# Causal masks moved from TensorE matmuls to VectorE multiplications, and one product moved a step later

## The chip, the cores and the metric

The kernel runs on 1 core of one Trainium2 chip. The core has TensorE (PE, with its weight loads shown apart as PEld), VectorE (DVE), ScalarE (ACT), GpSimd (POOL) and SyncE (SP), each with its own queue that is worked off in program order; they meet only through semaphores. The metric is device microseconds (us) for the whole program, as the median of the timed runs: 2013.51 us before (three runs, 2012.9 to 2017.65).

## The reference, cut to what matters

The program is a two-layer model over 16 sequences of 512 tokens with 128 features. Layer 0 adds to its normalized input a global attention, then a local attention, and a mixture of experts; layer 1 adds full attention and a second mixture of experts. The change touches the global attention of layer 0 alone:

```
q = split_heads(x @ wq, H)                 # 16 heads of 8 features
k, v = ...                                 # 4 key-value heads, repeated 4 times each
q, k = (qk_norm(rope(q)), qk_norm(rope(k)))
scores = einsum('bhqd,bhkd->bhqk', q, k) / sqrt(8)
scores = where(i >= j, scores, -1e30)      # causal mask
out    = softmax(scores) @ v
```

The local attention has the same form with a band of 32 tokens as its mask.

## The kernel before, in words

**Rounds.** The program is a software pipeline: round `k` has a segment A and then a segment B, and in it sequence `k` is in its first stage, `k-1` in its second, `k-2` in its third. Segment A of round `k` does the global attention of sequence `k`, beside the second expert matmuls and the heads of the local attention of `k-1`, and the projections and routing of layer 1 of `k-2`. Segment B does the local attention of `k-1`, the expert matmuls of `k`, and the layer-1 attention of `k-2`. All three sequences are there in the 14 rounds 2 to 15; round 0 has only the first and round 1 the first two. Every engine's program is written out by hand: each has its own `segment_a`, a loop over 40 steps `i`, and the order inside it is the order of its queue.

**Units and blocks.** The global attention is cut in 128x128 tiles: `qt` is the tile of queries, `kt` that of keys (`kt <= qt`), and a unit is one (`qt`, `g`, `kt`) for one of the 4 key-value heads `g`, with 4 query heads side by side, so 128 keys by 512 columns. `GLOBAL_UNITS` lists the 40 units, `qt` outermost, then `kt`, then `g`. The block of query tile q ends at unit `ENDS[q]` = 3, 11, 23, 39; its last four units are the diagonal ones (`kt == qt`): units 0 to 3, 8 to 11, 20 to 23 and 36 to 39. I call these four groups diagonal 0, 1, 2 and 3.

**One unit.** At every even step `i` TensorE writes the scores of units `i+2` and `i+3` into two banks of a ring of four (`scores_g`, L1485 on, with the matmul on L1482). For a diagonal unit it first puts the mask into each bank by a matmul of the identity with `masks16` (L1478: 0 or -30000, f16, 512 columns) and lets the scores add to it. ScalarE takes the exponential of a bank and writes it to `probs` in SBUF as f32 (`exps`, L649), which frees the bank. Four exponentials later TensorE multiplies them with the values (`values_products`, L1498, eight matmul instructions) and sums all `kt` of a block in one bank, `obank`. These products stand in TensorE's program at step `i` with `g == 0`, right after the scores of that step: those of units `i-4` to `i-1`.

**The end of a block.** After the last product of block q ScalarE copies `obank` to `oparts` (`oparts_copy`, step `ENDS[q]+1`), TensorE transposes it (`turn_sums`, `+3`, L1520), VectorE divides by the sums (`divide`, `+4`, L1126 and L1127), TensorE turns it back (`turn_out`, `+6`, L1527), VectorE copies it (`oT_copy`, `+7`, L1132) and TensorE projects it (`project_out`, `+9`, L1534). The last block's products come behind the loop, after the first two of four `hidden_shared` matmul groups (L1439).

**VectorE in segment A.** Before the change it holds nothing of the masks. Its work by step: 0 `attended_l` (L1119); 1 `combine` and `l1_moments` (L1092, L913 to L1140); 3 `place_tokens` (L1047 to L1062); 7 `divide`; 8 `l1_norm` (L1147); 9 `rope_turn` and `rope_add` (L972 to L983); 10 `oT_copy`; 11 `y_copy` (L1080), for which the expert matmuls of TensorE's step 13 wait; 12 `rope_lengths` and `rope_roots` (L987 to L1001); 15 and 17 `rope_stack` (L1007 to L1012), for which `turn_heads` (L1547) at steps 19 and 21 waits; 19 and 21 two `pick`s; 22 `y_copy`; 23 `l1_counts`; 25 `gate_weights`; 26 and 30 `l1_rotate` (L1166, L1168); 32 `l1_slots`; 36 `tiles_low` (L1035); 38 `layer_moments` (L913); then `y_copy` and `divide`. `l1_norm` is what TensorE's transpose of step 10 (L1540) reads, and `l1_logits` (L1588, step 12) follows from that. None of the early steps of this list waits for the exponentials of the round.

**ScalarE at the start of segment A.** Its last work of segment B is the GELU of the last expert tile; the exponentials use another table, which is loaded in between.

Of the kernel before, what the change touches and what calls it, by code (L numbers as in the profile page):

```python
# [9 lines left out]
ALU = mybir.AluOpType  # L10
# [3 lines left out]
P = 128  # L14
SEQS, LEN, D = 16, 512, 128
T = LEN // P
TOKENS = SEQS * LEN
H, KVH = 16, 4
HD = D // H
J = H // KVH  # L20
# [152 lines left out]
def global_unit(s, i):  # L173
    return UNITS_G * s + UNITS_L * max(0, s - 1) + i
# [9 lines left out]
def program(nc, a, out, seqs=SEQS, dbg=None):  # L184

    ctx = ExitStack()
    with ctx, nc.allow_non_contiguous_dma("weights are laid out once"):
# [18 lines left out]
        def const(name):  # L206
            return consts[:, CONST[name][0]:CONST[name][1]]
# [165 lines left out]
        def has(s):  # L373
            return 0 <= s < seqs
# [30 lines left out]
        filled = Signal("filled", None)  # L405
        evac = Signal("evac", None)
        pv = Signal("pv", UNITS_G + UNITS_L)
        oparts_sb = Signal("oparts_sb", BLOCKS_G + BLOCKS_L)
        osummed = Signal("osummed", BLOCKS_G + BLOCKS_L)
        otoks = Signal("otoks", BLOCKS_G + BLOCKS_L)  # L410
# [224 lines left out]
        def _(act):  # L635
# [55 lines left out]
            def segment_a(k):  # L691
                s, m, l = k, k - 1, k - 2
                if has(s):
                    exps_g(s, 0)
                    exps_g(s, 1)
                for i in range(UNITS_G):
                    if has(s):
                        if i % 2 == 0 and i + 2 < UNITS_G:
                            exps_g(s, i + 2)
                            exps_g(s, i + 3)  # L700
                        if i == 1:
                            act.wait_ge(gate_in.sem, gate_in.at(s, 1))
                            gate_exp.inc(nc.scalar.activation(gd[:, 1, :], gd[:, 0, :], ACT.Exp))
                        for q in range(T - 1):
                            if i == ENDS[q] + 1:
                                oparts_copy(global_block(s, q), P, global_unit(s, ENDS[q]))
                    if has(s) and i == A_RANKS:
                        copy_out(("ranks", s, 0), rank0[:, :, :].rearrange("p t e -> p (t e)"), 0, (T + 1) * E)
                    if has(m) and i == A_TURN_Y2:
                        act.wait_ge(xs_low.sem, xs_low.at(m, 4))  # L710
                        if has(s):
                            act.wait_ge(xn_lo.sem, xn_lo.at(s, 1))
                        copy_out(("y2T", m, 0), y2T[:, :], 0, LEN)
                    if has(m) and i == A_PROJECT_L:
                        if has(m + 1):

                            act.wait_ge(stacked_g.sem, stacked_g.at(m + 1, 2))
                        projected("proj_l", m, 0, QK, copied_l)
                        projected("proj_l", m, 1, QK, copied_l)
                        b = full("proj_l", m, 2)  # L720
                        evac.inc(nc.scalar.activation(V_l[:, :, :, 0:HD], b[:, 0:BLOCKS_L * 32].rearrange("p (b g d) -> p b g d", g=KVH, d=HD), ACT.Copy))
                    if has(l) and i == A_TURN_L1:
                        copy_out(("xn1T", l, 0), xn1T[:, :], 0, LEN)
                    if has(l) and i == A_LOGITS:
                        copy_out(("logits", l, 0), l_raw[:, :, :].rearrange("p t e -> p (t e)"), 0, T * E)
                    if has(l) and i == A_VALUES:
                        copy_out(("v1", l, 0), v1[:, :, :].rearrange("p t d -> p (t d)"), 0, LEN)
                    if has(m) and i in A_HEADS:
                        h = A_HEADS.index(i)
                        heads_copy("heads_l", m, 2 * h, QKT_l)  # L730
                        heads_copy("heads_l", m, 2 * h + 1, QKT_l)
                    if has(l) and i in A_ROT:
                        j = A_ROT.index(i)
                        for h in range(2):
                            copy_out(("rot", l, 2 * j + h), rot[:, j, h, :], 0, LEN)
                    if has(l) and i == A_L_RANKS:
                        act.wait_ge(l_entries.sem, l_entries.at(l, 0))
                        copy_out(("l_ranks", l, 0), rank[:, :, :].rearrange("p t e -> p (t e)"), 0, T * E)
                        act.wait_ge(l_gate_in.sem, l_gate_in.at(l, 1))
                        l_gate_exp.inc(nc.scalar.activation(gd1[:, 1, :], gd1[:, 0, :], ACT.Exp))  # L740
                    if has(s) and i == A_CWT:
                        b = full("cwT", s, 0)
                        evac.inc(nc.scalar.activation(cwT[:, :], b[0:E + 1, :], ACT.Copy))
                    if has(s) and i == A_TILES:
                        act.wait_ge(xn_lo.sem, xn_lo.at(s, 1))
                        tiles_copy(s, 0)
                if has(s):
                    gelu_shared(s, 0)
                    gelu_shared(s, 1)
                    oparts_copy(global_block(s, T - 1), P, global_unit(s, ENDS[T - 1]))  # L750
                    gelu_shared(s, 2)
                    gelu_shared(s, 3)
                    for n in GROUPS[0]:
                        gelu_tile(s, n)
# [86 lines left out]
        def _(v):  # L841
# [3 lines left out]
            def setup(ins):  # L845
                step[0] += 1
                ins.then_inc(setup_dve, 1)
                v.wait_ge(setup_dve, step[0])

            setup(nc.vector.tensor_copy(ident16[:, :], ident))  # L850
            setup(nc.vector.tensor_copy(masks16[:, 0, :], const("negcausal")))
            setup(nc.vector.tensor_copy(masks16[:, 1, :], const("negband")))
            setup(nc.vector.memset(lift[:, :], LIFT))
            for V in (V_g, V_l):
# [266 lines left out]
            def divide(n, nq):  # L1121
# [5 lines left out]
                otoks.inc(nc.vector.tensor_tensor(otok[0:nq, k, :, :].rearrange("p (g j) d -> p j g d", g=KVH), o[:, :, :, 0:HD],  # L1127
                                                  rden[0:nq, k, :, :].unsqueeze(3).to_broadcast([nq, J, KVH, HD]), ALU.mult))

            def oT_copy(n, q0, nq):  # L1130
                v.wait_ge(oturn.sem, n + 1)
                oT_sb.inc(nc.vector.tensor_copy(oT[:, q0:q0 + nq], misc[:, q0:q0 + nq]))  # L1132
# [77 lines left out]

            def segment_a(k):
                s, m, l = k, k - 1, k - 2
                for i in range(UNITS_G):
                    if has(s):
                        for q in range(T - 1):
                            if i == ENDS[q] + 4:
                                divide(global_block(s, q), P)
                            if i == ENDS[q] + 7:
                                oT_copy(global_block(s, q), q * P, P)
                    if has(l) and i == 0:  # L1220
                        attended_l(l)
# [159 lines left out]
        def _(pe):  # L1381
# [22 lines left out]
            def evacuated(*use):  # L1404
                pe.wait_ge(evac.sem, use_of[use] + 1)
# [78 lines left out]

            def scores_g(s, i):  # L1485
                qt, g, kt = GLOBAL_UNITS[i]
                scores("g", s, i, QKT_g, g, kt * P, qt * P, P, (0, 0) if kt == qt else None)

            def scores_l(s, i):
                b, g = LOCAL_UNITS[i]  # L1490
# [2 lines left out]

            def values_products(last, unit, nq, V, vblk, first, stop):

                evacuated(*last)
                for g in range(KVH):
                    pv.inc(nc.tensor.matmul(obank[VROWS * g:VROWS * (g + 1), 0:J * nq], V[:, vblk, g, :],  # L1498
                                            probs[:, (unit + g) % (3 * KVH), 0:J * nq], start=first, stop=stop))

            def values_g(s, i):
                qt, _, kt = GLOBAL_UNITS[i]
                if kt == 0:
                    pe.wait_ge(oparts_sb.sem, global_block(s, qt))
                if i == 0:
                    pe.wait_ge(values_sb.sem, values_sb.at(s, 1))
                values_products(("g", s, i + KVH - 1), global_unit(s, i), P, V_g, kt, kt == 0, kt == qt)

            def values_l(s, b):
                pe.wait_ge(oparts_sb.sem, local_block(s, b, seqs))  # L1510
# [117 lines left out]
            def segment_a(k):  # L1628
# [4 lines left out]
                for i, (qt, g, kt) in enumerate(GLOBAL_UNITS):  # L1633
                    if has(s):
                        if i % 2 == 0 and i + 2 < UNITS_G:
                            scores_g(s, i + 2)
                        if g == 0 and i:
                            values_g(s, i - KVH)
                        for q in range(T - 1):
                            if i == ENDS[q] + 3:  # L1640
                                turn_sums(global_block(s, q), P)
                            if i == ENDS[q] + 6:
                                turn_out(global_block(s, q), q * P, P)
                            if i == ENDS[q] + 9:
                                if q == 0 and has(l):
                                    pe.wait_ge(attn_l_used.sem, attn_l_used.at(l, 1))
                                project_out(q, wo_g, global_block(s, q) + 1)
# [186 lines left out]
```

## Time and profile before

| | |
|---|---|
| median of the timed runs | 2013.51 us (2012.9 to 2017.65) |
| the profiled execution | 2011.5 us |
| its span, first to last instruction | 2009.7 us |
| mean granted TensorE clock | 0.961 of full speed |
| busy share of the span | PE 87%, ACT 65%, PEld 56%, DVE 55%, POOL 27% |
| masks of the global attention on PE | 256 matmuls of 128x512, 78.2 us busy |
| masks of the local attention on PE | 384 matmuls, 320 of them 128x384 with 78.5 us busy |

Busy is the time in which an engine executes an instruction. The span is read best round by round: a round lasts some 112.6 us, and the rows below are those of segment A of round 8, which runs from 928.5 us to about 985 us. In a row of the timeline the first number is the start in us from the start of the span, the second the time to the end of the last of the merged instructions, so two starts side by side give the spacing, which is shorter than the duration where instructions overlap. The number in brackets is the idle time of the engine before the row, and behind it what ended that.

### The profile page before, as it was taken

To read this page: it belongs to the slowest core of one execution; us is meant where nothing else is said; L and a number is where in the kernel's file an instruction comes from. 1 tells how busy PE (TensorE), PEld (TensorE's weight loads), DVE (VectorE), ACT (ScalarE), POOL (GpSimd) and SP (SyncE) were. 2 spreads that over 40 slices of the span, in tenths; PEclk is the share of its full clock that TensorE was granted. 3 is DMA by queue.
4 is the path that set the end of the run, shared out by engine and by line. 5 is a ranking of instruction groups with operands and counts; after the bars stand their busy time and mean duration, and the time that the engine had idled before them with its cause. 6 is when DMAs were issued, how large, how long until landed. Compare 5 with 4: busy or idle time off the path is not lost.

```text
span 2009.7 us, 41290 instructions
## 1 busy us (share of the span) xinstructions
PE 1741.1 (87%) x13574; PEld 1126.5 (56%) x13574; DVE 1106.2 (55%) x4381; ACT 1311.6 (65%) x2521; POOL 540.7 (27%) x548
## 2 busy tenths in 40 slices
PE   0689898999999898999989898999989898998652
PEld 0265656656565656656565655656565655656342
DVE  3454555656556665656556565656556565635432
ACT  1557676767767676767767676776767676764420
POOL 0201224232131324232131324232131324230354
PEclk9999999999999999999999999999999999999866
DMA  6101010101001010101101010101101010100312
GB/s 172 36 12 46 23 51 22 52 21 45 27 21 48 28 51 22 53 21 38 34 22 48 27 51 22 53 21 33 37 22 50 27 47 21 52 16 27 88 27 21
DMA packets 119025, 77.18 MB, mean 38 GB/s; under 512 B 18001, under 2 KB 111642, under 8 KB 118810
## 3 DMA queue, kind: packets, MB, share of 16 engines
q1 hardware_dynamic: 103722, 55.58, 9.7%
q0 software_dynamic: 15104, 18.97, 3.6%
q8 instruction: 122, 2.00, 0.4%
q14 instruction: 77, 0.63, 0.1%
HBM read 40.89 MB, written 35.73 MB: 38 GB/s over the span
## 4 chain that ended last, share of the span: by engine, by line
PE 75%; ACT 11%; issue 6%; DVE 4%; DMA 1%; POOL 1%; SPq 1%; POOLq 0%; ACTq 0%; DVEq 0%
PE bank L1498 11%; PE bank L1429 10%; PE bank L1449 9%; PE bank L1482 6%; PE bank L1478 5%; ACT probs L649 4%; PE bank L1520 4%; PE bank L1462 3%; PE bank L1599 3%; PE bank L1426 3%; PE bank L1439 2%; PE bank L1534 2%; PE bank L1612 2%; PE bank L1547 2%; PE bank L1527 2%
## 5 line engine op out<-in xcount | busy, mean ns | idle before, releaser
L649 ACT ACTIVATE probs<-bank,lift 128x512 f32<-128x512 f32 (+2 forms) x1024 | 589.4, 638 | 143.5 <-PE bank L1482 140.2
L563 POOL TENSOR_TENSOR small<-small,consts 128x4 f32<-128x4 f32 x64 | 65.6, 1025 | 1113.5 <-DVE small L937 441.1
L1449 PE MATMUL bank<-w,hid 128*128 x1920 | 255.6, 279 | 0.3 <-DVE acc L1114 0.3
L1449 PEld LDWEIGHTS bank<-w,hid 128*128 128x128 f32 x1920 | 231.3, 192 | 33.0 <-issue 32.9
L1429 PE MATMUL bank<-xsT_hi,w_parts 128*128 128x128 f16 x1920 | 219.7, 224 | 0.4
L675 ACT ACTIVATE hid<-bank 128x512 f32<-128x512 f32 x240 | 142.6, 601 | 111.3 <-PE bank L1429 110.9
L1429 PEld LDWEIGHTS bank<-xsT_hi,w_parts 128*128 x1920 | 173.1, 98 | 42.7 <-issue 3.9
L1429 PE MATMUL bank<-xsT_lo,w_parts 128*128 128x128 f16 x960 | 193.0, 221 | 0.0
L1498 PE MATMUL bank<-probs,V_g 128*32 128x512 f32 x1280 | 172.2, 610 | 0.0
L1478 PE MATMUL bank<-masks,ident 128*128 128x384 f16 (+2 forms) x640 | 165.5, 340 | 5.7 <-ACT probs L649 3.5
L572 POOL DMA_INDIRECT xs_d<-xn,slotn x128 | 141.8, 1108 | 44.4 <-issue 44.4
L583 POOL DMA_INDIRECT yg<-y_d,slotn x128 | 137.3, 1073 | 38.1 <-issue 37.9
L1126 DVE RECIPROCAL rden<-bank 96x16 f32<-96x16 f32 (+2 forms) x160 | 40.3, 252 | 191.5 <-PE bank L1520 190.8
L1520 PE MATMUL bank<-consts,oparts 128*96 128x128 f32 (+2 forms) x640 | 106.3, 291 | 38.6 <-ACT oparts L661 36.8
L1482 PE MATMUL bank<-QKT_g 32*128 32x512 f16 x640 | 124.8, 389 | 14.8 <-ACT QKT_l L689 11.9
L592 POOL DMA_INDIRECT slot_d<-entry,slot x128 | 127.5, 996 | 37.1 <-issue 37.1
L1035 DVE TENSOR_TENSOR xsT_lo<-turned,xsT_hi 128x512 f16<-128x512 f32 x64 | 42.2, 659 | 156.1 <-ACT turned L671 156.1
L1132 DVE COPY oT<-bank 128x96 f32<-128x96 f32 (+2 forms) x160 | 41.9, 262 | 116.9 <-PE bank L1527 84.2
L1520 PEld LDWEIGHTS bank<-consts,oparts 128*96 128x96 f32 (+2 forms) x640 | 67.2, 133 | 67.5 <-issue 61.6
L1426 PE MATMUL bank<-delta,bias 128*128 128x512 f16 x240 | 93.2, 389 | 7.6 <-DVE xsT_lo L1035 7.6
L1429 PEld LDWEIGHTS bank<-xsT_lo,w_parts 128*128 x960 | 95.3, 99 | 0.0
L1482 PEld LDWEIGHTS bank<-QKT_g 32*128 32x128 f16 x640 | 30.1, 91 | 114.7 <-issue 56.2
(250 smaller groups left out, 3395.7 us busy)
## 6 DMA issues: line engine op xcount, KB each, us to landing
xs<-xs_d SPq DMA_DIRECT2D x16, 960.0 KB, 5.4
y_d<-yo SPq DMA_DIRECT2D x48, 256.0 KB
x<-x_dram SPq DMA_DIRECT2D x16, 256.0 KB, 2.8
xn_d<-xn SPq DMA_DIRECT2D x16, 256.0 KB, 2.8
out_dram<-out_sb SPq DMA_DIRECT2D x16, 256.0 KB, 2.3
y_d<-yo SPq DMA_DIRECT2D x16, 192.0 KB
hid<-in_L_ffn_w_dram SPq DMA_DIRECT2D x1, 2048.0 KB
xs_d<-xn,slotn POOLq DMA_INDIRECT x128
```

What stands on the lines that cost most here:

```text
L572: g_scattered.inc(nc.gpsimd.indirect_dma_start(xs_d, bass.IndirectOffsetOnAxis(ap=slotn[:, s % 2, k * T + t:k * T + t + 1], axis=0), xn[:, ...
L583: y_gathered.inc(nc.gpsimd.indirect_dma_start(yg[:, k, t, :], None, y_d, bass.IndirectOffsetOnAxis(ap=slotn[:, s % 2, k * T + t:k * T + t ...
L592: l_scattered.inc(nc.gpsimd.indirect_dma_start(slot_d, bass.IndirectOffsetOnAxis(ap=slot[:, k, t:t + 1], axis=0), entry[:, k, t, :], None, ...
L649: evac.inc(nc.scalar.activation(probs[:, unit % (3 * KVH), 0:n], b[:, 0:n], ACT.Exp, bias=lift[:, 0:1], scale=ATT_SCALE))
L675: evac.inc(nc.scalar.activation(hid[:, hid_slot(n), :], b[:, :], ACT.Gelu, scale=1.0 / W1_SCALE))
L1426: nc.tensor.matmul(b[:, :], bias[:, bass.ds(at[n], P)], delta[:, :], start=True, stop=False)
L1429: ins = nc.tensor.matmul(b[:, c * P:(c + 1) * P], w[:, bass.ds(at[n] * HC + c * P, P)], xh[:, g % 2, k * P:(k + 1) * P], start=False, stop ...
L1449: ins = nc.tensor.matmul(ybank[:, k * P:(k + 1) * P], hid[:, hid_slot(n), c * P:(c + 1) * P], w2[:, bass.ds(at[n] * HC + c * P, P)], start ...
L1478: nc.tensor.matmul(dst[d], ident16[:, :], masks16[:, m, at0:at0 + nq].unsqueeze(1).to_broadcast([P, J, nq]), start=True, stop=False)
L1482: filled.inc(nc.tensor.matmul(dst[d], QKT[rows, J, k_off:k_off + P], QKT[rows, 0:J, q0:q0 + nq], start=not mask, stop=True))
L1498: pv.inc(nc.tensor.matmul(obank[VROWS * g:VROWS * (g + 1), 0:J * nq], V[:, vblk, g, :], probs[:, (unit + g) % (3 * KVH), 0:J * nq], start= ...
L1520: ins = nc.tensor.transpose(misc[0:nq, j * P:(j + 1) * P], oparts[:, n % 2, j * nq:(j + 1) * nq], ident)
```

## The change: what it does

The mask of the global attention's diagonal units is no longer added on TensorE: `scores_g` passes no mask. `masks16[:, 0]` is made into 1 and 0 instead of 0 and -30000, and VectorE multiplies the exponentials of each diagonal unit with it, in place in `probs`, f32 by f16 broadcast over the four heads, 128x512 (`mask_unit`). It stands first in VectorE's step `i` of the unit `i`, and waits for the exponential of that unit. TensorE waits for the four multiplications of a diagonal before its products. Those products stand one step later than before (step `ENDS[q]+2`, behind what step `ENDS[q]+1` holds), and so do `oparts_copy`, `turn_sums`, `divide`, `turn_out`, `oT_copy` and `project_out` of blocks 0 to 2. The masks of the local attention remain as they are.

```diff
--- before.py
+++ after.py
@@ -405,6 +405,7 @@
         filled = Signal("filled", None)
         evac = Signal("evac", None)
         pv = Signal("pv", UNITS_G + UNITS_L)
+        masked = Signal("masked", T * KVH)
         oparts_sb = Signal("oparts_sb", BLOCKS_G + BLOCKS_L)
         osummed = Signal("osummed", BLOCKS_G + BLOCKS_L)
         otoks = Signal("otoks", BLOCKS_G + BLOCKS_L)
@@ -702,7 +703,7 @@
                             act.wait_ge(gate_in.sem, gate_in.at(s, 1))
                             gate_exp.inc(nc.scalar.activation(gd[:, 1, :], gd[:, 0, :], ACT.Exp))
                         for q in range(T - 1):
-                            if i == ENDS[q] + 1:
+                            if i == ENDS[q] + 2:
                                 oparts_copy(global_block(s, q), P, global_unit(s, ENDS[q]))
                     if has(s) and i == A_RANKS:
                         copy_out(("ranks", s, 0), rank0[:, :, :].rearrange("p t e -> p (t e)"), 0, (T + 1) * E)
@@ -848,7 +849,7 @@
                 v.wait_ge(setup_dve, step[0])
 
             setup(nc.vector.tensor_copy(ident16[:, :], ident))
-            setup(nc.vector.tensor_copy(masks16[:, 0, :], const("negcausal")))
+            setup(nc.vector.tensor_scalar(masks16[:, 0, :], const("negcausal"), 0.0, None, ALU.is_ge))
             setup(nc.vector.tensor_copy(masks16[:, 1, :], const("negband")))
             setup(nc.vector.memset(lift[:, :], LIFT))
             for V in (V_g, V_l):
@@ -1127,6 +1128,12 @@
                 otoks.inc(nc.vector.tensor_tensor(otok[0:nq, k, :, :].rearrange("p (g j) d -> p j g d", g=KVH), o[:, :, :, 0:HD],
                                                   rden[0:nq, k, :, :].unsqueeze(3).to_broadcast([nq, J, KVH, HD]), ALU.mult))
 
+            def mask_unit(s, i):
+
+                evacuated("g", s, i)
+                pr = probs[:, global_unit(s, i) % (3 * KVH), :].rearrange("p (j n) -> p j n", j=J)
+                masked.inc(nc.vector.tensor_tensor(pr, pr, masks16[:, 0, :].unsqueeze(1).to_broadcast([P, J, P]), ALU.mult))
+
             def oT_copy(n, q0, nq):
                 v.wait_ge(oturn.sem, n + 1)
                 oT_sb.inc(nc.vector.tensor_copy(oT[:, q0:q0 + nq], misc[:, q0:q0 + nq]))
@@ -1210,12 +1217,14 @@
 
             def segment_a(k):
                 s, m, l = k, k - 1, k - 2
-                for i in range(UNITS_G):
+                for i, (qt, g, kt) in enumerate(GLOBAL_UNITS):
                     if has(s):
+                        if kt == qt:
+                            mask_unit(s, i)
                         for q in range(T - 1):
-                            if i == ENDS[q] + 4:
+                            if i == ENDS[q] + 5:
                                 divide(global_block(s, q), P)
-                            if i == ENDS[q] + 7:
+                            if i == ENDS[q] + 8:
                                 oT_copy(global_block(s, q), q * P, P)
                     if has(l) and i == 0:
                         attended_l(l)
@@ -1484,7 +1493,7 @@
 
             def scores_g(s, i):
                 qt, g, kt = GLOBAL_UNITS[i]
-                scores("g", s, i, QKT_g, g, kt * P, qt * P, P, (0, 0) if kt == qt else None)
+                scores("g", s, i, QKT_g, g, kt * P, qt * P, P, None)
 
             def scores_l(s, i):
                 b, g = LOCAL_UNITS[i]
@@ -1493,7 +1502,8 @@
 
             def values_products(last, unit, nq, V, vblk, first, stop):
 
-                evacuated(*last)
+                if last:
+                    evacuated(*last)
                 for g in range(KVH):
                     pv.inc(nc.tensor.matmul(obank[VROWS * g:VROWS * (g + 1), 0:J * nq], V[:, vblk, g, :],
                                             probs[:, (unit + g) % (3 * KVH), 0:J * nq], start=first, stop=stop))
@@ -1504,7 +1514,9 @@
                     pe.wait_ge(oparts_sb.sem, global_block(s, qt))
                 if i == 0:
                     pe.wait_ge(values_sb.sem, values_sb.at(s, 1))
-                values_products(("g", s, i + KVH - 1), global_unit(s, i), P, V_g, kt, kt == 0, kt == qt)
+                if kt == qt:
+                    pe.wait_ge(masked.sem, masked.at(s, KVH * (qt + 1)))
+                values_products(None if kt == qt else ("g", s, i + KVH - 1), global_unit(s, i), P, V_g, kt, kt == 0, kt == qt)
 
             def values_l(s, b):
                 pe.wait_ge(oparts_sb.sem, local_block(s, b, seqs))
@@ -1634,14 +1646,16 @@
                     if has(s):
                         if i % 2 == 0 and i + 2 < UNITS_G:
                             scores_g(s, i + 2)
-                        if g == 0 and i:
+                        if g == 0 and i and kt:
                             values_g(s, i - KVH)
+                        if g == 1 and i > 1 and kt == 0:
+                            values_g(s, i - KVH - 1)
                         for q in range(T - 1):
-                            if i == ENDS[q] + 3:
+                            if i == ENDS[q] + 4:
                                 turn_sums(global_block(s, q), P)
-                            if i == ENDS[q] + 6:
+                            if i == ENDS[q] + 7:
                                 turn_out(global_block(s, q), q * P, P)
-                            if i == ENDS[q] + 9:
+                            if i == ENDS[q] + 10:
                                 if q == 0 and has(l):
                                     pe.wait_ge(attn_l_used.sem, attn_l_used.at(l, 1))
                                 project_out(q, wo_g, global_block(s, q) + 1)
```

## Rows read from the trace of the kernel before

**Rows 1.** The page, chain that ended last: share of the span by engine.

```profile
PE 75%; ACT 11%; issue 6%; DVE 4%; DMA 1%; POOL 1%; SPq 1%; POOLq 0%; ACTq 0%; DVEq 0%
```

**Rows 2.** Windows: length; busy us (count) of PE, PEld, DVE, ACT, POOL; clock; DMA.

```profile
928.50:944.40 15.90, 15.60 (x111) 9.69 (x109) 8.80 (x42) 13.11 (x25) 6.23 (x6) 1.00 0.05 15
944.40:957.90 13.50, 13.50 (x115) 8.84 (x115) 11.16 (x45) 9.55 (x18) 3.93 (x4) 1.00 0.40 118
```

**Rows 3.** Chain of waits through segment A of round 8: start, us, what.

```profile
929.56 0.76 issue
930.61 2.43 ACT probs L649 x4
...
938.76 0.43 PE bank L1478 x2
...
970.97 0.43 PE bank L1478 x2
```

**Rows 4.** Groups by form: line, shapes, count, busy us, mean ns, idle before.

```profile
L649 ACT ACTIVATE probs<-bank,lift 128x512 f32<-128x512 f32 x640 | 402.4, 692 | 100.7 <-PE bank L1482 100.5
...
L1478 PE MATMUL bank<-masks,ident 128*128 128x512 f16 x256 | 78.2, 388 | 3.9 <-ACT probs L649 3.0 <-ACT QKT_g L689 0.9
...
L1166 DVE TENSOR_TENSOR rot<-rot,consts 128x512 f32<-128x512 f32 x64 | 42.7, 687 | 27.3 <-ACT rot L665 27.0
...
L983 DVE TENSOR_TENSOR t<-t 128x640 f32<-128x640 f32 x32 | 26.3, 821 | 0.6
...
L1035 DVE TENSOR_TENSOR xsT_lo<-turned,xsT_hi 128x384 f16<-128x384 f32 x16 | 8.9, 558 | 24.2 <-ACT turned L671 24.2
```

**Rows 5.** Timeline of PE in segment A of round 8.

```profile
936.60 1.07 PE L1498 MATMUL bank<-probs,V_g 128*32 128x512 f32 x8
937.60 1.16 PE L1449 MATMUL bank<-w,hid 128*128 x8
938.59 0.59 PE L1478 MATMUL bank<-masks,ident 128*128 128x512 f16 x2
...
946.54 1.14 PE L1449 MATMUL bank<-w,hid 128*128 x8
947.62 0.39 PE L1482 MATMUL bank<-QKT_g 32*128 32x512 f16 x2
```

**Rows 6.** Timeline of DVE, from the end of round 7 on.

```profile
925.59 0.68 DVE L1119 TENSOR_TENSOR acc<-acc,bank 128x512 f32<-128x512 f32 x1
...
934.90 0.17 DVE L1047 TENSOR_SCALAR padded<-rank 128x8 int32<-128x8 f32 x1 [4.33 <-ACT rank L665]
...
940.13 0.26 DVE L1126 RECIPROCAL rden<-bank 128x16 f32<-128x16 f32 x1 [2.12 <-PE bank L1520]
...
940.63 1.10 DVE L1147 TENSOR_SCALAR xn<-xl,mv,small 128x128 f32<-128x128 f32 x4
941.65 0.48 DVE L972 TENSOR_TENSOR t<-qkv,consts 128x320 f32<-128x320 f32 x1
...
944.46 0.68 DVE L1080 COPY yo<-bank 128x512 f32<-128x512 f32 x1
945.06 0.81 DVE L987 TENSOR_REDUCE msum<-qn 128x80 f32<-128x640 f32 x1
...
949.18 0.26 DVE L1126 RECIPROCAL rden<-bank 128x16 f32<-128x16 f32 x1
...
974.10 0.69 DVE L1035 TENSOR_TENSOR xsT_lo<-turned,xsT_hi 128x512 f16<-128x512 f32 x1 [2.56 <-ACT turned L671]
974.71 0.87 DVE L913 BATCH_NORM_STATS2 stats<-x 128x6 f32<-128x128 f32 x4
```

**Rows 7.** PE at the end of segment A: the last block's products.

```profile
977.90 1.06 PE L1498 MATMUL bank<-probs,V_g 128*32 128x512 f32 x8
```

**Rows 8.** Windows of 5 us late in segment B of round 7.

```profile
905.00:910.00 5.00, 1.81 (x14) 1.39 (x14) 1.65 (x4) 2.76 (x6) 2.78 (x3) 0.96 0.19 53
910.00:915.00 5.00, 4.69 (x36) 3.83 (x35) 2.16 (x7) 2.96 (x5) 0.00 (x0) 0.70 0.00 0
```

## The prediction, written before the result was known

> **What bounds the kernel now.** I read the shares of the chain that ended last first: TensorE holds 75% of it, ScalarE 11%, VectorE 4% [rows 1]. Removing TensorE work should therefore pay, where that work is on the chain. Next the windows: from 928.5 to 944.4 us TensorE is busy 15.60 of 15.90 us and VectorE 8.80, from 944.4 to 957.9 TensorE 13.50 of 13.50 and VectorE 11.16 of 13.50 [rows 2]. So VectorE, at 55% over the span, is at 83% in just the stretch where it is to get more work. The chain through this round shows which masks count: at the start of segment A it runs through a pause of ScalarE (0.76 us, part of the change of table) and the first four exponentials, 930.61 for 2.43 us, not through the first four masks; the other mask pairs are on it, at 0.43 us each [rows 3]. Last the timeline of VectorE, because its queue order decides when the masks are ready [rows 6].
>
> **What the removed matmuls give.** There are 256 of 388 ns, 78.2 us busy [rows 4], which is 8 pairs in each of 16 rounds. The two pairs of diagonal 0 are covered by ScalarE: nothing. The other six are worth 0.43 us each on the chain [rows 3], 2.6 us a round, 41 us in all if nothing comes in their place.
>
> **What a mask costs on VectorE.** The trace has no such operation. The nearest is L1166, f32 times f32 in place, 128x512: 687 ns; two independent ones start 0.60 us apart, as y_copy and the reduction behind it do (944.46 to 945.06). Bounds are the 128x384 form at 558 ns and the 128x640 form at 821 ns [rows 4, 6], so a spacing of 0.47 to 0.73. I take 0.60, and 0.69 to the end of the last. 256 of them are 154 us more of VectorE, 9.6 us a round, all of it in segment A.
>
> **Where they stand: diagonal 0.** Before, VectorE starts attended_l at 925.59 and has finished it, combine and l1_moments when it starts to idle at 934.90 - 4.33 = 930.57: 4.98 us, done while TensorE still works on segment B. Now mask 0 stands ahead of them and waits for exponential 0, which ends at 930.61 + 0.69 = 931.30 [rows 3, 4]. Everything behind it in the queue is held: about 5.7 us of VectorE time are lost. Then come mask 0, attended_l, mask 1, combine and moments, masks 2 and 3: 931.35 + 4.98 + 3 x 0.60 + 0.69 = 938.8. TensorE now wants the products at step 5, behind the expert matmuls of step 4: before, products and these together ran from 936.60 to 938.59, so it wants them at 936.60 + 0.99 = 937.6 [rows 5]. It waits 1.2 us.
>
> **Diagonal 1, the dearest.** Behind mask 3 VectorE has place_tokens: from 934.90 to the idle before 940.13, 3.11 us. Then mask 8, divide (0.50), l1_norm (1.02), mask 9, rope_turn with rope_add (941.65 to 944.26: 2.61), mask 10, mask 11 [rows 6]. None waits for anything else, exponentials 8 to 11 being done by then. 938.73 + 3.11 + 3 x 0.60 + 0.50 + 1.02 + 2.61 + 0.69 = 948.5. TensorE's logits before step 13 ended at 946.54 [rows 5]; without the products (1.00) and the projection (0.42), now behind, without two mask pairs (0.86) and with the 1.2 us above, it gets there at 945.5. A transpose of l1_norm's result stops it for 0.5 us on the way, which is part of the same wait. From 948.5 it has products 1.00, projection 0.42 and the expert matmuls 1.08 and reaches the next scores at 951.0, against 947.62: 3.4 us late, both savings included. (y_copy, wanted by these expert matmuls, ends at about 949.4, in time.)
>
> **Diagonals 2 and 3.** VectorE goes on without a gap: oT_copy 0.20, y_copy 0.60, lengths and roots 4.12 (945.06 to 949.18), rope_stack 1.85, and only then the divide of block 1, whose result TensorE's turn_out of step 18 wants. That is 949.35 + 4.12 + 1.85 + 0.50 = 955.8, against about 955.3 when I shift TensorE's step 18 by its delay: 0.4 us more. The second stack, the first pick, masks 20 and 21, the second pick, mask 22, y_copy, mask 23 end at about 963.6, just before TensorE wants them (964.2, behind the rotation matmuls of step 24). The two pairs of diagonal 2 save 0.86: 2.9 us late. Diagonal 3 saves 0.86 more: 2.1 late. At the end tiles_low (974.10, now 2.5 later) is followed by mask 37, mask 38, layer_moments (1.88) and mask 39: 976.6 + 0.61 + 0.60 + 0.60 + 1.88 + 0.69 = 981.0, where TensorE wants the last products at 977.90 + 2.1 = 980.0 [rows 6, 7]. One more wait of 1.0: 3.1 us late at the end of segment A.
>
> **Is it made good later?** Segment B starts from the last block's output and keeps its order, so it shifts as a whole. VectorE then idles in front of exponential 0 again, so no debt is carried on, and none is paid. The scatter of tokens on GpSimd starts 3.8 us later, as place_tokens does (938.73 against 934.90), but its tiles are wanted only at step 34. SyncE's stores move by the same few us, with TensorE's next use of their buffers further off.
>
> **The sum.** 14 full rounds x 3.1 = 43.4. Round 1 has no layer-1 work: no wait at diagonal 0, but its lighter TensorE reaches diagonal 1 early and waits for the same rope work; I estimate +2.2. Round 0 has neither: -1.0. Together +44.6 us on the profiled execution's own 2011.5 us, span 2009.7 with 1.8 around it, so 2056; this execution lies 2.0 below the median of 2013.51, to which I add the same: 2058.
>
> The ends: with a mask at 0.47 the eight up to mask 11 come 1.0 us sooner and the last ones 0.4, some 1.4 less a round: +25. With 0.73 it is 1.4 more: +64. If a removed pair gave nothing because ScalarE's exponentials, not TensorE, carried those steps, up to 2.6 a round is missing: +81. If it gives the whole 0.53 between the starts of a mask pair and its scores, 0.6 more is saved: +36.
>
> **Rivals.** (1) Faster: VectorE's idle time takes the masks. It has 4.33 and 2.12 us of it around place_tokens [rows 6], against 7.2 for the 12 masks up to the products of diagonal 2. For it: the shares of the chain, and 55% of VectorE. If combine and moments were not held behind mask 0, masks 0 to 3 would be free and TensorE would wait about 1 us at diagonal 1: 1.6 saved a round, 1988. With no wait at all, 2.6 saved: 1972. It decides at VectorE's arrival at mask 11: before 945.4 instead of 948.5 the round is no slower. Against it: the queue is in order, and 5 us stand behind mask 0. (2) The clock: the waits of segment A make the chip lower TensorE's clock in each round. In segment B it did so after a window with TensorE busy only 1.81 of 5 us: the next five ran at 0.70, so 3.0 us at half of 2.4 GHz [rows 8]. The new wait around 945.5 to 948.5 leaves about 2.2 busy of 5. Some 3.4 us at half speed cost 1.7, in 14 rounds 24: 2082, and twice as long a stretch 2106. Against it: shorter gaps elsewhere leave the clock at 1.00 [rows 2]. The Trainium skill (TensorE: Matmul & The Clock Gate, HAM oscillation) warns of this case: waits that return in each round of a loop can make the clock fall in each. By that rule the result would be this rival's; rows 8 show such a fall once a round. (3) The masks cost but the products are not so late: if the wait at diagonal 1 is half, a round loses 1.6, about 2036.
>
> **How the numbers follow.** My forecast 50%, the clock 20%, the milder loss 20%, faster 8%, and 2% for a net of nothing. The range takes in the milder loss down to 2020, and the clock up to 2098. A measurement of this kernel tells about 0.3%, 6 us, from no change: faster 0.08, same 0.03, slower 0.89. Without the rivals the forecast's own range is 2038 to 2078.
>
> **What would show it.** In segment A of a full round: the masks at 0.60 spacing; VectorE idle some 5.7 us before mask 0; TensorE idle before L1498 about 1.2, 3.0, 0 and 1.0 us at the four diagonals, released by VectorE's masks; a round of 115.7 us instead of 112.6; VectorE on the chain with far more than 4%. It is wrong if TensorE does not wait at diagonal 1, or if a round's length changes by less than 1 us, or if the clock of 928 to 958 falls below 1.00.

## The result and the profile after

| | before | after |
|---|---|---|
| median of the timed runs | 2013.2 us (2011.71 to 2017.65, 4 runs) | 2091.5 us (2087.14 to 2096.72, 4 runs) |
| span of the profiled execution | 2009.7 us | 2092.3 us |
| mean granted TensorE clock | 0.961 | 0.934 |

The kernel is slower: 1.0386 times the time before, 95% interval 1.0354 to 1.0418. The forecast was 45 us slower, measured are 78. Here is the page after: busy shares, clock by slice, and the two groups that the change touches.

```profile
PE 1727.5 (83%) x13318; PEld 1129.4 (54%) x13318; DVE 1262.8 (60%) x4637; ACT 1314.5 (63%) x2521; POOL 558.4 (27%) x548
...
PEclk9689999999999999999999999999999999999876
...
L1508 PE MATMUL bank<-probs,V_g 128*32 128x512 f32 x1280 | 189.4, 666 | 61.3 <-DVE probs L1135 61.3
L1135 DVE TENSOR_TENSOR probs<-probs,masks 128x512 f32<-128x512 f32 x256 | 169.8, 686 | 110.1 <-ACT probs L650 108.9
```

The 256 masks last 686 ns each, as the 687 ns of [rows 4] promised. TensorE idles 61.3 us in front of its products, all of it for the masks, where it idled for none before. The shares of the chain that ended last add up to only some 13% of the span on this page, so [rows 1] has no usable answer, and the forecast's sign "VectorE on the chain with far more than 4%" can't be read; the waits take its place. Columns: engine and tile that waited, what released it, total us, times, longest.

```profile
DVE probs L1135 <- ACT probs L650: 108.9, 34, 6.6
PE bank L1508 <- DVE probs L1135: 61.3, 44, 3.0
PE bank L1532 <- ACT oparts L662: 44.4, 49, 1.7
PE bank L1600 <- ACT turned L666: 10.2, 16, 0.7
```

Segment A of round 8 begins 42.4 us later than before. Its windows, to be held against [rows 2] (same columns):

```profile
971.00:986.90 15.90, 13.98 (x103) 9.29 (x101) 12.54 (x49) 13.28 (x26) 3.70 (x4) 1.00 0.02 6
986.90:1000.40 13.50, 10.86 (x77) 7.42 (x78) 12.69 (x44) 6.74 (x13) 7.37 (x6) 0.87 0.25 75
```

TensorE has 1.92 us and 2.64 us of idle time where it had 0.30 and none, and in the second window the clock is 0.87, where it was 1.00. Both show in TensorE's timeline, the first of which rows answer to [rows 5] (start, us to the end, what, and in brackets the idle time before and its releaser):

```profile
981.08 1.06 PE L1508 MATMUL bank<-probs,V_g 128*32 128x512 f32 x8 [0.91 <-DVE probs L1135]
...
987.47 1.06 PE L1600 MATMUL bank<-router,turned 128*128 128x8 f32 x8 [0.63 <-ACT turned L666]
...
990.60 1.81 PE L1508 MATMUL bank<-probs,V_g 128*32 128x512 f32 x8 [2.07 <-DVE probs L1135]
...
1007.46 1.07 PE L1508 MATMUL bank<-probs,V_g 128*32 128x512 f32 x8
...
1009.47 0.63 PE L1532 MATMUL bank<-consts,oparts 128*128 128x128 f32 x4 [0.62 <-ACT oparts L662]
...
1025.35 1.06 PE L1508 MATMUL bank<-probs,V_g 128*32 128x512 f32 x8 [1.43 <-DVE probs L1135]
```

The products of diagonals 0, 1, 2 and 3 wait 0.91, 2.07, 0 and 1.43 us. Those of diagonal 1 then take 1.81 us instead of 1.06: they run at 1.2 GHz, and over these 5 us the clock is 0.66 (a window of the same columns):

```profile
990.50:995.50 5.00, 4.90 (x25) 2.97 (x26) 4.56 (x17) 1.15 (x2) 3.78 (x5) 0.66 0.33 105
```

VectorE's timeline, against [rows 6]:

```profile
973.75 0.69 DVE L1135 TENSOR_TENSOR probs<-probs,masks 128x512 f32<-128x512 f32 x1 [5.64 <-ACT probs L650]
974.35 0.68 DVE L1120 TENSOR_TENSOR acc<-acc,bank 128x512 f32<-128x512 f32 x1
974.95 0.68 DVE L1135 TENSOR_TENSOR probs<-probs,masks 128x512 f32<-128x512 f32 x1
...
979.65 1.29 DVE L1135 TENSOR_TENSOR probs<-probs,masks 128x512 f32<-128x512 f32 x2
...
989.26 1.29 DVE L1135 TENSOR_TENSOR probs<-probs,masks 128x512 f32<-128x512 f32 x2
```

It idles 5.64 us with `attended_l` and all behind it ready but queued behind mask 0. A mask is followed 0.60 us later by the next instruction (973.75 to 974.35), and mask 11 ends at 990.55.

### The profile page after: what moved, and what is told of

It is laid out like the page before. It is cut to its first block and busy times, and to the rows that moved or that the text cites. A ratio compares the mean times of both kernels' runs of the same rounds, so it can differ in the third digit from the quotient of the medians.

```text
span 2092.3 us, 41062 instructions
## 1 busy us (share of the span) xinstructions
PE 1727.5 (83%) x13318; PEld 1129.4 (54%) x13318; DVE 1262.8 (60%) x4637; ACT 1314.5 (63%) x2521; POOL 558.4 (27%) x548
## 5 line engine op out<-in xcount | busy, mean ns | idle before, releaser
L564 POOL TENSOR_TENSOR small<-small,consts 128x4 f32<-128x4 f32 x64 | 76.3, 1192 | 1229.5 <-DVE small L938 472.2
L1458 PEld LDWEIGHTS bank<-w,hid 128*128 128x128 f32 x1920 | 245.2, 202 | 49.6 <-issue 49.5
L1458 PE MATMUL bank<-w,hid 128*128 x1920 | 270.4, 290 | 0.3 <-DVE acc L1115 0.3
L1508 PE MATMUL bank<-probs,V_g 128*32 128x512 f32 x1280 | 189.4, 666 | 61.3 <-DVE probs L1135 61.3
L1135 DVE TENSOR_TENSOR probs<-probs,masks 128x512 f32<-128x512 f32 x256 | 169.8, 686 | 110.1 <-ACT probs L650 108.9
L573 POOL DMA_INDIRECT xs_d<-xn,slotn x128 | 149.3, 1166 | 44.4 <-issue 44.4
L662 ACT ACTIVATE oparts<-bank 128x384 f32<-128x384 f32 (+2 forms) x160 | 81.7, 511 | 123.1 <-PE bank L1508 122.4
L1532 PE MATMUL bank<-consts,oparts 128*96 128x128 f32 (+2 forms) x640 | 105.3, 290 | 46.2 <-ACT oparts L662 44.4
L1532 PEld LDWEIGHTS bank<-consts,oparts 128*96 128x96 f32 (+2 forms) x640 | 69.5, 134 | 69.6 <-issue 63.7
```

The source lines that it names most:

```text
L573: g_scattered.inc(nc.gpsimd.indirect_dma_start(xs_d, bass.IndirectOffsetOnAxis(ap=slotn[:, s % 2, k * T + t:k * T + t + 1], axis=0), xn[:, ...
L1135: masked.inc(nc.vector.tensor_tensor(pr, pr, masks16[:, 0, :].unsqueeze(1).to_broadcast([P, J, P]), ALU.mult))
L1458: ins = nc.tensor.matmul(ybank[:, k * P:(k + 1) * P], hid[:, hid_slot(n), c * P:(c + 1) * P], w2[:, bass.ds(at[n] * HC + c * P, P)], start ...
L1532: ins = nc.tensor.transpose(misc[0:nq, j * P:(j + 1) * P], oparts[:, n % 2, j * nq:(j + 1) * nq], ident)
```

## Where a round's time went

The 13 distances between the diagonal-0 products of rounds 2 to 15, taken from the timelines, average 113.25 us before and 118.31 after (the 112.6 us taken ahead for a round before was a little short). "At 1.2 GHz" is the time per round at the lower clock in the trace's clock records, in brackets the part in segment A. "Masks" are TensorE's waits for VectorE's masks at the four diagonals, averaged over the same 13 rounds.

| kernel | median us | round | at 1.2 GHz | masks |
|---|---|---|---|---|
| before | 2013.2 | 113.25 | 4.73 (0.00) | none |
| after | 2091.5 | 118.31 | 9.19 (5.76) | 0.91, 1.99, 0, 1.11 |
| no_masks | 1974.2 | 110.62 | 4.73 (0.00) | none |
| shift_only | 2053.4 | 116.16 | 7.61 (2.36) | none |
| shift_filler | 2038.5 | 114.85 | 4.20 (0.00) | none |
| filler | 2071.6 | 117.12 | 5.25 (1.05) | 0.91, 0.21, 0, 1.10 |
| order0 | 2074.0 | 116.97 | 8.40 (5.25) | 0, 1.76, 0, 1.09 |
| order1 | 2092.6 | 118.56 | 9.98 (5.49) | 0.91, 0, 0, 1.10 |
| no_shift | 2153.4 | 122.77 | 18.32 (13.33) | 2.00, 2.94, 0.03, 1.10 |
| order_all | 2030.7 | 114.42 | 6.83 (2.10) | none |
| order_noshift | 1996.4 | 112.26 | 6.04 (0.00) | 0, 0.12, 0, 0 |
| order_best | 1981.4 | 111.22 | 5.51 (0.00) | 0, 0.02, 0, 0 |

An estimate of the 5.06 us, from this table and from TensorE's waits in the same 13 rounds: removed matmuls -2.63 (no_masks), mask waits +4.01, the lower clock +2.23 (half of 9.19 - 4.73, as if TensorE had work all that time, so rather too much), waits for ScalarE's copies +1.25 (0.63 at L1600, where there was none before, and 2.67 at L1532 against 2.05), waits for VectorE's divide +0.17 (0.52 at L1539 against 0.35). That is 5.0 of 5.06. In shift_only the clock (1.44), ScalarE's copies (0.67 and 0.62) and the divide (0.09) make 2.8 of 2.91.

## The experiments

Each kernel ran beside the one before on the same chip; that one's median was 2012.04 to 2014.21 us. A ratio is to that median, with its 95% interval in brackets. In the code, `...` stands for lines left out.

**The masks alone (no_masks).** The kernel before, with the global causal masks left out on every engine.

```diff
-  scores("g", s, i, QKT_g, g, kt * P, qt * P, P, (0, 0) if kt == qt else None)
+  scores("g", s, i, QKT_g, g, kt * P, qt * P, P, None)
```

> The kernel before with the causal masks of the global attention left out altogether, on no engine, and no step moved: that part of the computation is missing. It prices the removed matmuls. Theory: 2.6 us a round, 41 us, so about 1972 us. Rival (ScalarE carries these steps): less than 1 us a round, 2000 us or more.

1974.2 us, ratio 0.9798 [0.9774, 0.9823]: 38 us less, 2.63 a round, and the same time at 1.2 GHz. The gain forecast from the chain (41 us) was nearly all there.

**The moved step alone (shift_only).** The kernel before, masks still on TensorE, products and what follows them one step later.

```diff
-                        if g == 0 and i:
+                        if g == 0 and i and kt:
                             values_g(s, i - KVH)
+                        if g == 1 and i > 1 and kt == 0:
+                            values_g(s, i - KVH - 1)
...
-                            if i == ENDS[q] + 3:
+                            if i == ENDS[q] + 4:
                                 turn_sums(global_block(s, q), P)
...
```

> The kernel before with one part of the change alone: the products of a diagonal block and all that follows them (copy, transposes, divide, projection) one step later, masks still on TensorE. Theory (queue order of VectorE and the clock make the 5.0 us a round): near nothing, about +0.6 us a round from a later copy of block 2, so 2013 to 2025 us. Rival (the later products themselves are the loss): most of the 78 us, 2060 or more.

2053.4 us, ratio 1.0195 [1.0175, 1.0215]: missed. The moved step costs 41 us with no mask on VectorE, though its expectation gave it 12 at most. Its timeline in round 8, and two windows, the first of round 4 and the second of the same place in round 8 (columns as in [rows 2]):

```profile
967.32 1.06 PE L1588 MATMUL bank<-router,turned 128*128 128x8 f32 x8 [0.68 <-ACT turned L665]
968.31 1.06 PE L1498 MATMUL bank<-probs,V_g 128*32 128x512 f32 x8
...
986.54 0.63 PE L1520 MATMUL bank<-consts,oparts 128*128 128x128 f32 x4 [0.62 <-ACT oparts L661]
```

```profile
500.00:507.00 7.00, 6.25 (x37) 3.52 (x34) 6.62 (x21) 4.36 (x9) 5.49 (x5) 0.76 0.27 85
964.80:971.80 7.00, 6.25 (x48) 3.99 (x45) 6.62 (x22) 5.12 (x11) 5.48 (x5) 1.00 0.27 87
```

The products of diagonal 1 used to stand ahead of `l1_logits` and to cover ScalarE's copy of `turned`; now TensorE waits 0.68 us for that copy. A like wait of 0.62 us comes at L1520. And in 10 of the rounds 2 to 15 the clock falls right there: at the same place of the round TensorE is busy 6.25 of 7.00 us both times, with the clock at 0.76 in round 4 and at 1.00 in round 8.

**Is the clock a cause or only seen? (filler, shift_filler).** Unused matmuls of 256 columns: 16 in the after kernel ahead of the wait at diagonal 1, and in shift_only 6 ahead of `l1_logits`.

```diff
+                if qt == 1 and kt == qt:
+                    if has(s - 2):
+                        pe.wait_ge(attn_l_used.sem, attn_l_used.at(s - 2, 1))
+                    for _ in range(FILL):
+                        nc.tensor.matmul(abank[:, 0:256], ident16[:, :], delta[:, 0:256], start=True, stop=True)
```

> The changed kernel with 16 unused matmuls of 256 f16 columns into a free bank, some 1.7 us, ahead of TensorE's wait for the masks of diagonal 1; their result is overwritten. They fit inside the 2.07 us wait. Theory with the clock as a part of the loss: the clock stays at 1.00 through segment A, and each round gets 1 to 2 us shorter: 2065 to 2080 us although work was added. Rival (the clock's fall costs nothing beyond the waits): 2092 us or more.

> The kernel before with only the moved step, as in shift_only (2053 us), and 6 unused f16 matmuls of 256 columns (about 0.65 us) ahead of the logits of layer 1, where TensorE waits 0.68 us for ScalarE. Theory (the moved step costs so much because the clock falls in that stretch, the waits themselves being 0.68 and 0.62 us a round): the fall is rarer, 2030 to 2042 us, with the waits' own 1.3 us a round left. Rival (the clock there has another cause, or the loss is not the clock's): 2050 us or more.

filler: 2071.6 us, 1.0286 [1.0267, 1.0306]; shift_filler: 2038.5 us, 1.0129 [1.0101, 1.0157]. Both held. Adding work to TensorE took 20 us off the one and 15 off the other, with no other engine's queue touched: time at 1.2 GHz in segment A fell from 5.76 to 1.05 and from 2.36 to 0.00. In filler's round 8 the clock still fell, for 3.4 us, but on work that nobody needs:

```profile
974.77 1.06 PE L1606 MATMUL bank<-router,turned 128*128 128x8 f32 x8 [0.64 <-ACT turned L667]
975.68 3.52 PE L1522 MATMUL bank<-delta,ident 128*128 128x256 f16 x16
979.13 1.07 PE L1509 MATMUL bank<-probs,V_g 128*32 128x512 f32 x8
```

So the lower clock is a cause. It is worth at least the 20 us that filler won; the +2.23 a round of the estimate above would make it 31.

**Is it the queue order? (order0, order1).** order0: masks 0 to 3 stand behind `combine` and `l1_moments`. order1: masks 8 to 11, `oT_copy(0)` and `y_copy(m, 1)` stand ahead of `rope_turn`.

```diff
-                        if kt == qt:
+                        if kt == qt and qt:
                             mask_unit(s, i)
...
                     if has(s) and i == 3:
+                        for u in range(KVH):
+                            mask_unit(s, u)
                         place_tokens(s)
```

```diff
...
+                    if has(s) and i == 9:
+                        for u in range(8, 12):
+                            mask_unit(s, u)
+                        oT_copy(global_block(s, 0), 0, P)
                     if has(m) and i == 9:
+                        y_copy(m, 1)
                         rope_turn("l", copied_l, m)
                         rope_add()
-                    if has(m) and i == 11:
-                        y_copy(m, 1)
```

> The changed kernel with one thing moved in VectorE's queue: masks 0 to 3 stand behind combine and l1_moments instead of ahead of and between them. Theory (work held behind mask 0 is the first cause): no wait at diagonal 0, place_tokens 3.8 us earlier, some 1.3 to 3 us less a round, 2045 to 2073 us; a wait at diagonal 1 remains because rope_turn still stands between masks 9 and 10. Rival (the amount of VectorE work decides, not its order): no change, 2092 us.

> The changed kernel with another thing moved in VectorE's queue: masks 8 to 11, oT_copy and y_copy stand ahead of rope_turn; masks 0 to 3 stay ahead of combine. Theory: masks ready 2.6 us earlier, the wait at diagonal 1 gone or below 0.5 us, the clock's fall in segment A rarer; rope_stack 0.6 us later than before the move, so turn_heads may wait a little: 2045 to 2070 us. Rival (amount, not order): no change, 2092 us.

order0: 2074.0 us, 1.0302 [1.0274, 1.033], just above what was expected: the wait at diagonal 0 went, that at diagonal 1 hardly. order1: 2092.6 us, 1.041 [1.0392, 1.0428]: missed, no gain at all. Its timeline and waits say why:

```profile
984.77 1.94 PE L1511 MATMUL bank<-probs,V_g 128*32 128x512 f32 x8
...
994.13 0.33 PE L1542 MATMUL bank<-consts,otok 128*128 128x128 f32 x1 [1.25 <-DVE otok L1128]
```

```profile
PE bank L1542 <- DVE otok L1128: 42.3, 29, 4.2
PE bank L1511 <- DVE probs L1135: 31.7, 31, 2.2
```

The products no longer wait, but `turn_out` now waits for the divide of block 1: 42.3 us where the after kernel had 9.3 (L1539). That divide didn't come later. Counted from mask 0 it starts 23.5 us on in the after kernel and 23.7 here, because the same work stands ahead of it in both:

```profile
969.83 0.69 DVE L1135 TENSOR_TENSOR probs<-probs,masks 128x512 f32<-128x512 f32 x1 [5.66 <-ACT probs L650]
...
993.51 0.25 DVE L1127 RECIPROCAL rden<-bank 128x16 f32<-128x16 f32 x1
```

In the after kernel this row stands at 997.21, with mask 0 at 973.75. TensorE only gets there sooner, and now waits there for VectorE, no longer at diagonal 1: the wait has moved on to the next reader of the queue. The products also still run at 1.2 GHz (1.94 us), though the last wait ahead of them was ScalarE's 0.68 us, at 983.57. As in the estimate above, with 2.02 for the masks, 2.22 for the divide, 1.30 for ScalarE's copies and 2.63 for the clock, less 2.63, a round comes to 5.5 us more, and 5.31 were measured.

**The masks at the old steps (no_shift).** The after kernel with products, `divide` and the rest where they were before.

```diff
-                        if g == 0 and i and kt:
+                        if g == 0 and i:
                             values_g(s, i - KVH)
-                        if g == 1 and i > 1 and kt == 0:
-                            values_g(s, i - KVH - 1)
...
```

> The changed kernel with its masks on VectorE, but the products and what follows them at their old steps. Theory (VectorE's queue sets when the masks are ready, so the position of the products only decides how long TensorE waits): 2.2 us at diagonal 0 and over 3 us at diagonal 1 instead of 0.9 and 2.1, the small waits for ScalarE gone, together within 1% of the changed kernel: 2075 to 2110 us. Rival (the moved step makes half of the loss by itself, as it did alone, 41 us): about 2050 us.

2153.4 us, 1.0705 [1.0687, 1.0723]: missed, it is much slower than expected.

```profile
1002.45 1.35 PE L1508 MATMUL bank<-probs,V_g 128*32 128x512 f32 x8 [2.00 <-DVE probs L1135]
...
1013.93 1.94 PE L1508 MATMUL bank<-probs,V_g 128*32 128x512 f32 x8 [2.95 <-DVE probs L1135]
```

The waits at diagonals 0 and 1 grew by 1.09 and 0.95 us, about the time of one step, as expected; but the clock now fell behind both, and 18.32 us of a round ran at 1.2 GHz. Half of the 9.13 more is 4.6 us a round, which the expectation had left out. It is an upper estimate: with the 2.04 of waits, and less ScalarE's 1.25, it would make 5.4 us, and the round is 4.46 longer. So with this VectorE order the moved step saves 62 us, while it costs 41 where the masks are on TensorE.

**VectorE's queue laid out anew (order_all, order_noshift).** order_all is the after kernel with another VectorE order in segment A: masks 0 to 3 behind the moments, 8 to 11 with `oT_copy` and `y_copy` ahead of the rope work, the roots split so that the divide of block 1 comes between them, masks 20 to 23 ahead of the picks, the two picks and `l1_counts` together at step 20, and 36 to 39 around `tiles_low`, ahead of `layer_moments`. order_noshift is the same with products at the steps of before.

```diff
...
                     if has(m) and i == 12:
                         rope_lengths("proj_l", m, None)
-                        rope_roots(3)
+                        rope_roots(1)
+                    if has(s) and i == 13:
+                        divide(global_block(s, 1), P)
+                    if has(m) and i == 14:
+                        rope_roots(2)
...
                     if has(s) and i == 36:
+                        masks(36, 38)
                         tiles_low(s, 0)
+                        masks(38, 40)
```

> The changed kernel, products still one step later, with VectorE's queue laid out anew: masks 0 to 3 behind l1_moments; 8 to 11, oT_copy and y_copy ahead of rope_turn; 20 to 23 ahead of the first pick; 36 to 39 ahead of layer_moments; divide of block 1 between the root steps. Theory: no waits for masks. What is left is the moved step (+41 us) and the removed matmuls (-39 us): 2005 to 2025 us. Rival (154 us more of VectorE work stop it anyway): above 2050 us.

> The same order of VectorE's queue, and the products at their old steps. Theory: masks ready about when the products want them, at most 1 us of waits a round: 1975 to 2000 us, below the kernel before. Rival: the masks of diagonals 1 and 2 come too late without the extra step, 2013 us or more.

order_all: 2030.7 us, 1.0105 [1.0082, 1.0128], missed: 6 us above what was expected; the wait shown next, which the expectation didn't have, costs it 1.17 us a round. order_noshift: 1996.4 us, 0.9925 [0.9908, 0.9941], held: the masks on VectorE, all 256, and the kernel is faster than before. What TensorE still had to wait for, where it did not before, is the stacks, pushed back by the masks:

```profile
947.57 0.73 PE L1571 MATMUL bank<-ident,stack 128*128 128x128 f16 x10 [0.99 <-DVE stack L1013]
```

**One more move (order_best).** order_noshift with the first half of `rope_turn` ahead of the divide of block 0, at step 5.

```diff
...
+                    if has(m) and i == 5:
+                        rope_turn("l", copied_l, m, [0])
...
                         y_copy(m, 1)
-                        rope_turn("l", copied_l, m)
+                        rope_turn("l", copied_l, m, [1])
```

> order_noshift (1996 us) with the first half of rope_turn moved ahead of the divide of block 0, into 1.68 us in which VectorE idles. Theory: rope_stack 0.9 us earlier, TensorE's wait of 0.99 us at turn_heads nearly gone, 1980 to 1990 us. Rival (the next wait takes its place, or divide of block 0 gets late): 1996 us.

1981.4 us (1980.53 to 1987.67), ratio 0.9841 [0.9818, 0.9864], held. It beats both kernels: 32 us under the one before, 110 under the one after. The stack wait is gone from the full rounds (0.02 us each), and the waits for masks come to 1.1 us over the whole program:

```profile
PE bank L1522 <- DVE probs L1135: 1.1, 4, 0.4
...
942.46 0.73 PE L1573 MATMUL bank<-ident,stack 128*128 128x128 f16 x10
```

## Where the prediction was right and where it failed

**Held: what the masks cost and what the matmuls give.** 0.60 us spacing and 0.69 to the end, as taken. The removal was put at 41 us, and no_masks measures 38.

**Held: the queue as the mechanism.** Aligned by the 42.4 us, the products of diagonal 0 start at 938.68 (forecast 938.8), mask 11 ends at 948.15 (948.5), the products of diagonal 2 start at 965.06 (964.2). That the order of VectorE's queue is what makes the masks dear is shown by two pairs that differ in it alone: 2091.5 against 2030.7 us (after, order_all) and 2153.4 against 1996.4 (no_shift, order_noshift). The new order moves more than the masks, and no run has it with the masks on TensorE. By the waits for VectorE it would have saved little there: at L1527 they are 0.35 us a round before.

**Held in sum, not one by one: the waits.** 0.91, 1.99, 0 and 1.11 us on average against 1.2, 3.0, 0 and 1.0. The wait at diagonal 1 is in two pieces: 0.63 us are spent a little earlier, at L1600 on ScalarE, so 2.62 together. The 0.4 us at `turn_out(1)` came as no wait in round 8 and as 0.17 on average, but 0.62 us more came at L1532, on ScalarE, which the forecast has nowhere. All in all some 5.4 us against 5.6, which would have made a round 2.8 longer where the forecast said 3.1.

**Misjudged: the moved step.** The text gave the masks all of the loss at diagonal 1, and of the moved step it followed VectorE's part and the projection. What the products had hidden, ScalarE's copies of `turned` and `oparts`, got no price. In the sum this cost little, since the mask of that diagonal is awaited anyway; by itself the step costs 41 us (shift_only), so that taking the masks' waits away could not have given back what the text implies: order_all still has both waits, and is slower than before.

**Failed: the clock, as a rival and not as a term.** The sum let the clock stay at 1.00 through segment A and gave its fall 20%. It happened: in each of the rounds 2 to 15 the clock falls in segment A, for 5.76 us a round, where it never did before, and with segment B there are 4.46 us more at 1.2 GHz, so about 2.2 us a round. That is the step by which the full round is 5.06 longer and not 3.1. Rival 2 had put it at 1.7 a round, 24 us in all, or twice that; filler alone wins 20. The Trainium skill (TensorE: Matmul & The Clock Gate, HAM oscillation) warned of waits that return with each round of a loop and lower the clock in each; the trace agrees, with 0.87 against 1.00 in that stretch. The argument against it, that shorter gaps elsewhere leave the clock at 1.00, did not carry: in shift_only the clock fell in 10 of 14 rounds where TensorE's only new wait ahead was 0.68 us. Nor does every wait bring a fall: behind the 1.11 us at diagonal 3 the after kernel shows none.

**Failed in size: rounds 0 and 1.** Put at -1.0 and +2.2, they came out at +8.2 and +6.8. Round 1 waits 3.03 us at diagonal 1 and 1.03 at diagonal 3. In round 0 the last products wait 2.16 us, and the clock, at 1.00 before from 80 us on, stays at half until 93 us. Before, then after (columns as in [rows 2]):

```profile
80.00:90.00 10.00, 8.81 (x60) 2.62 (x59) 2.13 (x10) 8.41 (x15) 6.82 (x7) 1.00 0.16 54
```

```profile
80.00:90.00 10.00, 10.00 (x40) 2.71 (x42) 1.95 (x7) 7.05 (x12) 6.13 (x7) 0.50 0.14 48
```

13 us at half speed are 6.5 us, most of that round's 8.2. What holds the clock down there isn't settled.

**The sum.** Forecast were 44.6 us, measured in the two profiled spans 82.6: the start of the diagonal-0 products of round 0 gives -1.3, round 0 +8.2, round 1 +6.8, the 13 distances of full rounds 65.7 in all, and what is left of the last round +3.2. So of the 38 us missing some 25 are in the full rounds, at 5.06 instead of 3.1, and some 14 in rounds 0 and 1, less 1.3 at the start. The direction was right and 2091.5 lies in the range; but the likeliest case was not the one that happened, rival 2 was (2082 to 2106). The mark set as "it is wrong if the clock of 928 to 958 falls below 1.00" was met.

**Open.** Why the clock falls in some rounds of shift_only and not in others, at like busy time and like waits, and why it fell in order1 without a long wait: no run here tells that apart. What spreads the lower clock over segment B differently in each kernel (3.43 us a round after, 4.73 before) wasn't tried.

## What to carry to other kernels

When work moves to an engine with an in-order queue, its busy share says little: ask of each new instruction what it waits for and what stands ready behind it, and lay out the queue by when each result is wanted. The masks placed each at its own step came with a loss of 78 us; in queues laid out by need, with the products left at their old steps, with a gain of 32. A matmul group that is moved a step later also uncovers what it hid, and a new wait of TensorE that returns every round can cost twice, once as idle time and once at the lower clock, so the second price belongs in the sum or at least in the range.

## What the runs showed of the hardware

The clock of TensorE fell with hardly any idle time: in shift_only's round 4 it was 0.76 over 7 us with TensorE busy 6.25 of them, and its only wait there was 0.68 us, ahead of eight matmuls of 8 columns. In segment A of the after kernel it fell in each of the rounds 2 to 15, in all but one at the waits ahead of diagonal 1 (0.63 and 1.99 us on average), and in none behind the 1.11 us at diagonal 3. And work that nobody reads made the kernel faster: 6 unused matmuls a round took 15 us off the whole.
